# A second sample group from image rows on TensorE, and the ring tile of the MLP summed on TensorE

**Profiler page.** One profiled execution on the slowest core, in us unless ns is written; L12 is line 12 of the kernel. 1 busy time (PEld: TensorE's weight loads), 2 busy tenths in 40 slices (PEclk: granted clock), 3 DMA queues, 4 the chain that ended last, 5 costly groups with the idle time before them and its releaser, 6 DMA issues.

```text
span 8870.3 us, 85702 instructions
## 1 busy us (share of the span) xinstructions
PE 5289.1 (60%) x24752; PEld 3416.9 (39%) x24752; DVE 5566.7 (63%) x12091; ACT 2769.2 (31%) x6449; POOL 6563.5 (74%) x6898
## 2 busy tenths in 40 slices
PE   4446575556756576555665566654767556564566
PEld 2234353334533344333443344432444334342345
DVE  4666666666666666666575656665666665665555
ACT  2223232323323233222333233332323233232233
POOL 6777777777777777777777777777777777777771
PEclk7678787777877788777887778876878778776778
DMA  6333323232332323232232323332232322222220
GB/s 106 73 75 70 74 70 78 66 76 68 72 75 68 76 66 76 73 72 71 69 78 69 74 68 72 74 75 69 67 81 68 76 67 66 73 64 66 62 65 16
DMA packets 851881, 625.60 MB, mean 71 GB/s; under 512 B 551018, under 2 KB 734562, under 8 KB 851472
## 3 DMA queue, kind: packets, MB, share of 16 engines
q0 software_dynamic: 221200, 452.62, 19.0%
q1 hardware_dynamic: 629600, 167.72, 10.9%
q10 hardware_dynamic: 672, 0.24, 0.0%
HBM read 549.46 MB, written 70.57 MB: 70 GB/s over the span
## 4 chain that ended last, share of the span: by engine, by line
POOL 64%; issue 23%; PE 5%; DMA 4%; DVE 3%; ACT 1%; SPq 0%; POOLq 0%; DVEq 0%; another core or an unknown queue 0%; ACTq 0%
POOL ring L707 64%; DMA ring<-column_table,idx_r 4%; PE bank L1508 1%; PE bank L1544 1%; DVE y L1042 1%; PE bank L1517 1%; PE bank L1432 0%; PE bank L1684 0%; PE bank L1596 0%; DMA wts_r<-corner_weight 0%; DVE ring L1032 0%; PE bank L1661 0%; PE bank L1492 0%; DVE st L959 0%; PE bank L1495 0%
## 5 line engine op out<-in xcount | busy, mean ns | idle before, releaser
L707 POOL DMA_INDIRECT ring<-column_table,idx_r x6860 | 6539.9, 953 | 2128.9 <-issue 2052.9
L1032 DVE TENSOR_TENSOR ring<-ring,bank 128x4608 f32<-128x4608 f32 x196 | 970.2, 4950 | 1017.5 <-POOLq L718 1016.3
L1042 DVE TENSOR_REDUCE y<-ring 128x128 f32<-128x4608 f32 x196 | 1571.7, 8019 | 16.7 <-remote 14.6
L1489 PE MATMUL bank<-ident,xn 112*128 112x112 f32 x224 | 54.9, 400 | 1701.8 <-DVE xn L968 1701.8
L1508 PE MATMUL bank<-kT,qT 128*112 128x448 f32 (+3 forms) x1792 | 823.4, 552 | 158.4 <-DVE arena L1144 151.3
L1544 PEld LDWEIGHTS bank<-v,pT 112*112 112x112 f32 x6496 | 815.1, 181 | 258.6 <-issue 183.9
L1544 PE MATMUL bank<-v,pT 112*112 112x128 f32 x6496 | 849.8, 277 | 53.7 <-DVE pT L1177 53.6
L1144 DVE TENSOR_SCALAR_CACHE_REDUCE arena<-bank 112x448 f32<-112x448 f32 x672 | 416.4, 624 | 525.1 <-PE bank L1508 496.8
L1517 PE MATMUL bank<-ident,arena 112*112 112x112 f32 x3248 | 499.3, 275 | 394.4 <-ACT arena L828 394.2
L1489 PEld LDWEIGHTS bank<-ident,xn 112*128 112x128 f32 x224 | 37.1, 217 | 1711.0 <-issue 1711.0
L1432 PE MATMUL bank<-xflat,stripes 116*128 116x448 f32 (+1 forms) x1120 | 586.5, 649 | 110.4 <-ACT xflat L790 110.4
(11 more groups left out here) (179 smaller groups left out, 7323.2 us busy)
## 6 DMA issues: line engine op xcount, KB each, us to landing
ring<-column_table,idx_r POOLq DMA_INDIRECT x6860
xflat<-dense_rows SPq DMA_DIRECT2D x56, 406.0 KB
column_table<-proj SPq DMA_DIRECT2D x196, 112.0 KB
corner_weight<-wts_s SPq DMA_DIRECT2D x56, 252.0 KB
wts_r<-corner_weight SPq DMA_DIRECT2D x196, 72.0 KB
hT<-dense_rows SPq DMA_DIRECT2D x224, 56.0 KB
tin<-tokens SPq DMA_DIRECT2D x56, 224.0 KB, 3.0
out<-xn SPq DMA_DIRECT2D x56, 224.0 KB
```

The costliest lines, as they stand in the source:

```text
L707: pool.indirect_dma_start(ring[:, r, e * CORNERS:(e + 1) * CORNERS, :].rearrange("p s c -> p (s c)"), None, source, bass.IndirectOffsetOnA ...
L1032: dve.tensor_tensor(corners, corners, wts_p.unsqueeze(2).broadcast_to([128, GP * CORNERS, CG]), ALU.mult)\
L1042: dve.tensor_reduce(y[:, k % BLK % 2].rearrange("p (g c) -> p g c", g=G), ring[:, bass.ds(t % RING, 1)].rearrange("p o (g e) c -> p (o g) ...
```

**Old kernel.**

| | before |
|---|---|
| median of three runs | 8851.87 us |
| profiled execution | 8872.1 us, span 8870.3 us |
| GpSimd (POOL) busy | 6563.5 us, 74% |
| VectorE (DVE) busy | 5566.7 us, 63% |
| TensorE (PE) busy | 5289.1 us, 60%; weight loads 3416.9 us |
| ScalarE (ACT) busy | 2769.2 us, 31% |
| granted TensorE clock | 0.778 of full |
| chain that ended last | POOL 64%, issue 23%, PE 5%, DMA 4%, DVE 3% |

**Computes.**

```python
xp = x @ w_in + b_in
h = gelu(batch_norm(depthwise_conv3x3(x)))
offset = (h @ w_off + b_off).reshape(N, H, W, GROUP, P, 2)           # GROUP 4, P 9
mask = softmax((h @ w_msk + b_msk).reshape(N, H, W, GROUP, P), axis=-1)
samp = bilinear_sample(img, iy, ix, Hin, Win)                        # 4 corners of 32 channels
y = einsum('nghwpc,nhwgp->nhwgc', samp, mask_sm).reshape(N, H, W, C) @ w_out + b_out
x = x + gamma1 * layer_norm(y, ln1_g, ln1_b)
m = gelu(x @ w_fc1 + b_fc1) @ w_fc2 + b_fc2
x = x + gamma2 * layer_norm(m, ln2_g, ln2_b)
t = tokens(x)
t = t + attention(ln(t))
t = t + two_of_eight_experts(ln(t))
```

**Change tried.** Two samples of the 36 (the last two of group 3) come from the image rows, so each tile has 34 gathers and the ring tile is 136 corners long in place of 144. The dense part of a chunk has ten stages for five: two ahead of the attention's first transposes, two in each of the four query blocks. The turned tokens move from bank 0 to bank 5, and the first sample's `part` is kept in the second query block, the second sample added after the attention. The places are set ahead of the layer norm. The tile inside the MLP is multiplied by VectorE as before, but added up by TensorE behind fc2, with identity matmuls into bank 7, and copied to `y` by ScalarE, which also frees the ring slot; the next tile's weights are kept after that. The other tiles' reduction is cut into one of three groups and one of the last group.

```diff
-FETCHED = GP - 1
+DENSE = 2
+FETCHED = GP - DENSE
+XN_BANK = 5
+EARLY = 2
+STAGES = DENSE * (NB // 2)
...
-        ring = sb("ring", [128, RING, GP * CORNERS, CG])
+        ring = sb("ring", [128, RING, FETCHED * CORNERS, CG])
...
@@ ScalarE, mlp, hats, attention
                 if between:
                     p, _, k = between
+                    act.wait_ge(ring_summed, FIRST + 2 * s + half + 1)
+                    act.sem_inc(ring_free, 1)
+                    act.activation(y[:, k % BLK % 2], bank[7][:, 256:256 + C], ACT.Copy).then_inc(y_made, 1)
                     keep_weights(p, n, k + 1)
...
+                sample, pair = stage // (NB // 2), stage % (NB // 2)
+                if pair == 0:
+                    act.wait_ge(d_placed, FIRST + DENSE * gd + sample + 1)
+                for k in (2 * pair, 2 * pair + 1):
                     if stage:
-                        act.wait_ge(d_summed, FIRST + gd * NB + k - 1)
...
+                        act.wait_ge(d_summed, FIRST + (DENSE * gd + sample) * NB + k - 1)
+                    act.activation(hat[k % 2], place[sample], ACT.Abs, bias=dcol[0:2 * PAD, k:k + 1]).then_inc(d_distance, 1)
...
+                if now:
+                    for stage in range(EARLY):
+                        hats(gd, stage)
                 act.wait_ge(xn_turned, FIRST + g + 1)
...
                     if now:
-                        hats(gd, q)
+                        hats(gd, EARLY + 2 * q)
...
+                        if now and c == j // 2:
+                            hats(gd, EARLY + 2 * q + 1)
...
-                if now:
-                    hats(gd, NT)
@@ VectorE, sum_up, mlp, keep_part, attention
+                step.did(dve.tensor_reduce(
+                    y[:, k % BLK % 2, 0:(G - 1) * CG].rearrange("p (g c) -> p g c", g=G - 1),
+                    products[:, 0:whole].rearrange("p (g e) c -> p g c e", g=G - 1), AX.X, ALU.add))
                 dve.tensor_reduce(
...
+                    y[:, k % BLK % 2, (G - 1) * CG:], products[:, whole:].rearrange("p e c -> p c e"), AX.X, ALU.add)\
                     .then_inc(y_made, 1)
...
                 if between:
-                    tile(*between)
+                    multiply(*between)
                 dve.wait_ge(fc2_made, FIRST + s * 2 + half + 1)
...
+                    dve.tensor_tensor(part[:, f % 2], bank[0][:, 0:CH], row_wts[0], ALU.mult).then_inc(d_kept, 1)
+                else:
+                    dve.wait_ge(d_kept, FIRST + DENSE * gd + sample)
+                    step.did(dve.tensor_tensor(row_wts[sample], bank[0][:, 0:CH], row_wts[sample], ALU.mult))
+                    step.wait()
+                    dve.tensor_tensor(part[:, f % 2], part[:, f % 2], row_wts[sample], ALU.add).then_inc(d_kept, 1)
...
+                if now:
+                    set_places(dense_chunk(*now)[2])
                 dve.wait_ge(tok_in[buf], (s + h) * 16)
...
                 layer_norm(tin[:, buf], xn, NT, TT, 1e-5).then_inc(xn_made, 1)
-                if now:
-                    set_places(dense_chunk(*now)[2])
...
+                        if now and q == 1 and c == 0:
+                            keep_part(*now, 0)
@@ TensorE, mlp, sum_ring, attention
+                if between:
+                    sum_ring(s, half, *between)
+
+            def sum_ring(s, half, p, n, k):
+
+                t = p * PAIR_TILES + n * BLK + k
+                pe.wait_ge(weighted, FIRST + t + 1)
+                step = P9 * CORNERS
+                short = FETCHED * CORNERS - (G - 1) * step
+                for e in (0, *range(short, step), *range(1, short)):
+                    n_groups = G if e < short else G - 1
+                    ins = pe.matmul(bank[7][:, 256:256 + n_groups * CG], ident[:, :],
+                                    ring[:, t % RING, e:e + (n_groups - 1) * step + 1:step, :],
+                                    start=(e == 0), stop=(e == short - 1))
+                ins.then_inc(ring_summed, 1)
...
+                if now:
+                    for stage in range(EARLY):
+                        sum_columns(di, gd, stage)
                 pe.wait_ge(xn_made, FIRST + g + 1)
                 for t in range(NT):
-                    ins = pe.transpose(bank[0][:, t * TT:(t + 1) * TT], xn[:, t, :], ident[0:TT, 0:TT])
+                    ins = pe.transpose(bank[XN_BANK][:, t * TT:(t + 1) * TT], xn[:, t, :], ident[0:TT, 0:TT])
...
                     if now:
-                        sum_columns(di, gd, q)
+                        sum_columns(di, gd, EARLY + 2 * q)
...
+                        if now and c == j // 2:
+                            sum_columns(di, gd, EARLY + 2 * q + 1)
...
-                if now:
-                    sum_columns(di, gd, NT)
```

More of the change, by code:

```diff
@@ L98, in build @@
     tok_d = nc.dram_tensor("tokens", (NTOK, C), F32).ap()
-    row_d = nc.dram_tensor("dense_rows", (N * NJ, ROWS_KEPT, CH), F32).ap()
+    row_d = nc.dram_tensor("dense_rows", (N * NJ, DENSE, ROWS_KEPT, CH), F32).ap()
     ctx = ExitStack()
@@ L153, in build @@
         stripes = sb("stripes", [2 * PAD, NB, DY * CG])
-        drow = sb("drow", [TT, ROWS_KEPT, NT])
-        dtmp = sb("dtmp", [TT, 4, NT])
-        dint = sb("dint", [TT, NT], I32)
+        drow = sb("drow", [TT, DENSE, ROWS_KEPT, NT])
+        dtmp = sb("dtmp", [TT, 4, DENSE, NT])
+        dint = sb("dint", [TT, DENSE, NT], I32)
         part = sb("part", [128, 2, CH])
-        column_row, stripe_row, place, row_wts = xflat[0:2 * PAD, 0], xflat[0:2 * PAD, 1], hT[0:2 * PAD, 1], hT[:, 0]
+        rows_b = sb("rows_b", [2 * PAD, 2, CH])
+        wts_b = sb("wts_b", [128, CH])
+        rows = (xflat[0:2 * PAD], rows_b[:, :, :])
+        place = (hT[0:2 * PAD, 1], rows_b[:, 0])
+        row_wts = (hT[:, 0], wts_b[:, :])
         hats2 = xflat[0:2 * PAD].rearrange("p a n -> p (a n)")
         hat = (xflat[0:2 * PAD, 0], xflat[0:2 * PAD, 1])
-        ring = sb("ring", [128, RING, GP * CORNERS, CG])
+        ring = sb("ring", [128, RING, FETCHED * CORNERS, CG])
         x0 = ring[0:TT].rearrange("p r e c -> p (r e c)")[:, 0:NJ * NT * C]\
@@ L271, in build @@
         y_made = sem("y_made")
+        ring_summed = sem("ring_summed")
         y_turned = sem("y_turned")
@@ L508, in store_rows @@
                 with nc.allow_non_contiguous_dma("one value of a token"):
-                    sp.dma_start(row_d[i * NJ + j].rearrange("q (t p) -> p q t", p=TT), drow[:, :, :])\
+                    sp.dma_start(row_d[i * NJ + j].rearrange("k q (t p) -> p (k q) t", p=TT),
+                                 drow.rearrange("p k q t -> p (k q) t"))\
                         .then_inc(d_rows_out, 16)
@@ L516, in load_stripes @@
                     sp.sem_inc(passed, 1)
-                sp.wait_ge(d_kept, FIRST + i * NJ)
+                sp.wait_ge(d_kept, FIRST + DENSE * i * NJ)
                 sp.sem_inc(passed, 1)
@@ L529, in load_rows @@
                 p, f = fronts_done(fronts)
-                sp.wait_ge(d_kept, FIRST + gd)
+                sp.wait_ge(d_kept, FIRST + DENSE * gd)
                 sp.sem_inc(passed, 1)
@@ L537, in load_rows @@
                 sp.sem_inc(passed, 1)
[L538 to L541, removed]
+                for k in range(DENSE):
+                    sp.dma_start(rows[k].rearrange("p a n -> p (a n)"),
+                                 row_d[gd, k, 0:2].rearrange("a n -> (a n)").partition_broadcast(2 * PAD))\
                         .then_inc(d_rows_in, 16)
+                    for dy in range(DY):
+                        sp.dma_start(row_wts[k][dy * CG:(dy + 1) * CG], row_d[gd, k, 2 + dy].partition_broadcast(CG))\
+                            .then_inc(d_rows_in, 16)
             def dense(now):
@@ L777, in mlp @@
                     p, _, k = between
+                    act.wait_ge(ring_summed, FIRST + 2 * s + half + 1)
+                    act.sem_inc(ring_free, 1)
+                    act.activation(y[:, k % BLK % 2], bank[7][:, 256:256 + C], ACT.Copy).then_inc(y_made, 1)
                     keep_weights(p, n, k + 1)
             def hats(gd, stage):
-                ks = (2 * stage, 2 * stage + 1)
-                for k in ks:
+                sample, pair = stage // (NB // 2), stage % (NB // 2)
+                if pair == 0:
+                    act.wait_ge(d_placed, FIRST + DENSE * gd + sample + 1)
+                for k in (2 * pair, 2 * pair + 1):
                     if stage:
-                        act.wait_ge(d_summed, FIRST + gd * NB + k - 1)
[L786 to L789, removed]
+                        act.wait_ge(d_summed, FIRST + (DENSE * gd + sample) * NB + k - 1)
+                    act.activation(hat[k % 2], place[sample], ACT.Abs, bias=dcol[0:2 * PAD, k:k + 1]).then_inc(d_distance, 1)
+                act.wait_ge(d_distance, FIRST + DENSE * gd * NB + 2 * stage + 2)
                 act.activation(hats2, hats2, ACT.Relu, bias=dcol[0:2 * PAD, NB:NB + 1], scale=-1.0)\
@@ L793, in dense @@
             def dense(now):
```

(91 more changed lines are left out.)

**Estimate beforehand.** GpSimd's gathers were taken to bound the kernel: 8852 - 245 = 8607 us at best. About 14 us of added work per chunk against 18 of slack left about half the 245 won: 8720 us, range 8605 to 8920.

**After the run.** Slower: a run takes 1.9% more time than it did.

The changed kernel takes 9026.11 us (median of 8 runs, 9001.26 to 9051.76) against 8851.01 us: ratio 1.0193, 95% interval 1.0178 to 1.0207. It is slower by 175 us.

The account below looks back on a forecast made before the run.

Parts of the forecast that it names:

- the comparison of that order with GpSimd: Per chunk: other engines at 157 - 18 + 14 = 153 us, GpSimd at 149 us, so about half of 245 us won.
- The gathers' price: On GpSimd: one gather fewer in each of 196 tiles, at 1.2526 us each, 245 us in all.
- The pace that the chain was set against: Kernel before, per chunk of 448 tokens: 3.5 tiles, about 157 us.
- 18 us that VectorE waited for GpSimd: Slack of the other engines: 1016.3 us of waits, about 5.2 us per tile, some 18 us per chunk.
- 8 fewer: GpSimd after the change: asks for 8 us fewer per chunk, 149 us.
- the prediction's own chain of 153 us: Other engines per chunk after the change: 157 - 18 + 14 = 153 us.
- The dense stages: Second sample's five stages per chunk, through ScalarE and TensorE: about 3.7 us each, 18 us unoverlapped, 10 estimated exposed.
- 3 less 2 for VectorE's work: VectorE per chunk: earlier places and second row product add about 3 us; shorter products and reductions give back about 2.
- The room that the prediction saw ahead of the attention: TensorE's wait for normalized tokens, 1701.8 us over 56 chunks, partly GpSimd's lateness: two stages move into it.
- The sum on TensorE: MLP's tile: VectorE loses an 8.0 us reduction, TensorE gains 36 identity matmuls, 10.5 us behind fc2; counted plus 3 us.
- The way to the slower side that the prediction named: No stage overlaps, chain grows 24 us to 163 per chunk, GpSimd waits for ring slots: about 9,150 us; slower 0.24.

**Why the prediction was wrong.**

The main cause: the second dense sample lengthens the fixed order of TensorE, ScalarE and VectorE by 17 us per chunk, and that order, not GpSimd, now sets the time. Two kernels were run with GpSimd's limit taken away: 24 gathers per tile, zeros for the other corners, all else unchanged. Then the kernel before needs 137.9 us per chunk over 49 chunks and the changed one 155.6; with all its gathers, the kernel before had a pace of 153.5. The 245 us of gathers that were saved lie off the path: the changed kernel with 24 gathers, where GpSimd idles for 2815.7 us, still took 8992 us. With the sum of the MLP's tile put back on VectorE and the two dense samples kept, the kernel took 8960.7 us, still 0.95% above the kernel before on the same chip (8877.7). So much is shown. The step that failed is the comparison of that order with GpSimd: the prediction set 153 us per chunk against 157, and it was 155.6 to 156.1 against 153.5.

**The gathers' price was right, and its use was not.** 196 x 1.25 us did leave GpSimd's work. It could have become time only as far as the other engines kept up.

**The pace that the chain was set against was too long.** The prediction took 157 us per chunk for the kernel before, subtracted 18 us that VectorE waited for GpSimd, and had 139 us for the chain of the other engines. Without GpSimd's limit that chain took 137.9. But the pace over 49 chunks was 153.5 us, which is what the gathers give: 3.5 tiles x 35 x 1.2526 = 153.4. The prediction names no source for the 157; it is near the whole time divided by the chunks, 8852 / 56 = 158, which has the start and the tail in it. That 139 came out close is partly luck: 153.5 - 18 would have been 135.5, so a pace that was 3.5 us too long and a slack that was over 2 us too large (15.6 us were there) offset each other. The same slip made GpSimd ask for "8 fewer" us per chunk; one gather in each of 3.5 tiles is 4.4 us.

Nor does the sum give the forecast. From 157 to 153 is 4 us per chunk, 224 us over 56 chunks, which is most of the 245 and not half: the sum ends at 8628 us, and 8720 does not follow from it. Set against 153.5, the prediction's own chain of 153 us saves 0.5 us per chunk, 28 us in all. This step alone is 196 of the 398 us between 8628 and 9026.

**The dense stages were under-priced, above all in TensorE's time.** The prediction priced five stages at 18 us, took 10 as exposed, and added 3 less 2 for VectorE's work: 11. With 24 gathers, the changed kernel took 156.2 us per chunk (15th to 42nd) and the kernel before with only the sum moved 139.4: the second sample and what came with it cost 16.8 us, of which 6.7 lie ahead of the attention, 7.1 in its query blocks and 3.0 behind them. A matmul of a stage was priced as one record of 0.65 us, but each is two records (1120 records for 560 matmuls before). TensorE's busy time for the two matmuls of a stage was 2.09 us on average before (586.5 / 280) and 2.31 after (1294.2 / 560), not 1.3. That is 12.6 us more of matmuls per chunk where the prediction had 6.5. It shows on the chain that ended last, too. The lines of that chain, first of the kernel before with the sum moved (span 8011.9 us, dense matmuls in L1439) and then of the changed kernel (span 8989.9 us, L1477), both with 24 gathers:

```profile
PE bank L1530 8%; PE bank L1566 7%; PE bank L1706 6%; PE bank L1499 5%; PE bank L1618 5%; PE bank L1439 5%; PE bank L1683 5%; PE bank L1539 4%; DVE y L1048 4%; PE bank L1479 3%; PE bank L1484 3%; DMA tin<-tokens 2%; DMA tokens<-z 2%; ACT arena L833 1%; PE bank L1704 1%
```

```profile
PE bank L1477 13%; PE bank L1571 7%; PE bank L1607 6%; PE bank L1659 5%; PE bank L1747 4%; PE bank L1537 4%; PE bank L1580 4%; PE bank L1724 4%; ACT xflat L804 3%; DVE ring L1051 3%; ACT xflat L806 3%; PE bank L1517 2%; PE bank L1522 2%; SPq L534 2%; ACT arena L847 2%
```

From 5% to 13% of the span (5.3% and 13.2% to one more place) is some 13 to 14 us per chunk. This is a reading of the chain, not a test: no run left the second sample's matmuls out.

The room that the prediction saw ahead of the attention, TensorE's 1701.8 us of waiting for the normalized tokens, was not room for these stages. Part of it was GpSimd's lateness, as the prediction said: in the kernel before with 24 gathers the wait was 1040.9 us, and with the sum moved as well 682.5. The rest was not free. The timeline of the changed kernel around one such place shows it, first TensorE, then VectorE (start us, us, instruction, count, idle before; L1531 is the sum of the MLP's tile, L1471 the two early stages, L1546 the transposes, L1134 the first sample's place, L986 the last normalized tokens):

```profile
2619.47 8.20 PE L1531 MATMUL bank<-ring,ident 128*128 128x128 f32 x72
2636.96 3.32 PE L1471 MATMUL bank<-xflat,stripes 116*128 116x448 f32 x4 [9.28 <-ACT xflat L805]
2642.11 3.35 PE L1471 MATMUL bank<-xflat,stripes 116*128 116x448 f32 x4 [1.83 <-ACT xflat L805]
2645.26 0.95 PE L1546 MATMUL bank<-ident,xn 112*128 112x112 f32 x4
```

```profile
2628.40 4.69 DVE L1050 TENSOR_TENSOR ring<-ring,bank 128x4352 f32<-128x4352 f32 x1 [2.48 <-ACT bank L769]
...
2633.85 0.63 DVE L1134 SCALAR_TENSOR_TENSOR hT<-xflat 116x448 f32<-116x448 f32 x1
...
2639.07 0.33 DVE L986 TENSOR_SCALAR xn<-tin,mv,nwt 112x128 f32<-112x128 f32 x1
```

TensorE idles for 9.28 us, but the stages need the places, which VectorE makes only after its product, the first sample's at 2634.5. The tokens are ready at 2639.4, 4.9 us later; the two stages hold TensorE until 2645.3, so here the transposes come 5.9 us late. What had looked like idle time was time in which VectorE had not yet made what either user needs. The Trainium skill, "TensorE: Matmul & The Clock Gate", section "Step-by-step: what each phase is for", says that matmuls stay in program order and only weight loads are pulled ahead; the trace agrees, with 5.9 us between ready tokens and their transposes.

Nor do the stages hide in the query blocks. Each goes from ScalarE to TensorE and back, since the pair of hats is one buffer. With ScalarE's half of the second sample left out and its matmuls kept (24 gathers), 3.9 us per chunk came back (8762 us); some 13 of the 17 us remained. Moving the two early stages behind the first scores (24 gathers) won 5.0 us ahead of the attention and lost 8.0 after it (9198 us), so that was no free stretch either.

The loads of the second sample's rows and row weights were not in the sum at all. VectorE waited for them once per image, 83.1 us in all after the start, or 1.7 us per chunk, where before it waited for none there. How much of this is lost time no run took apart.

**The sum on TensorE was priced too high.** The prediction counted plus 3 us per chunk. Alone, without GpSimd's limit, it costs 54 us in all, 1.2 us per chunk; in the changed kernel, putting it back on VectorE brought the pace over 49 chunks from 156.1 to 154.1 us, about 2 (measured on two chips). Its 72 matmul records ran in 8.20 us, not 10.5, and VectorE waited 2.5 us for the weights at the place above.

**The start was left out.** The first two chunks' dense samples run in the open, with no attention beside them. The first ten stages, from the first distance to the end of the last ramp, took 46 us (233.95 to 280.28) where five had taken 20 (199.28 to 219.34), and the second set 46 for 23. That is 49 of the 97 us by which the first attention starts later. In the stretches around them VectorE waited 39.6 us for the loads of the rows where it had waited 22.0; no run took the rest apart.

The way to the slower side that the prediction named, no overlap, a chain longer than GpSimd's pace and GpSimd waiting for ring slots (401.2 us, 28.8 before), is near to what happened, at 156 us per chunk where it said 163. It had the stages too cheap and hid too little of them: by an estimate with the measured matmul time a stage is 0.66 x 2 + 1.04 + 2.31 = 4.7 us and five are 23, of which 16.8 us were exposed.

**What to carry to other kernels.**

Work taken from the engine that limits counts only down to the next limit, so measure that limit before: starve the first one of work, as with 24 gathers here, and read the pace that is left (137.9 us against 153.5). Compare it with the pace of the steady stretch, not with the whole time divided by the chunks. Price added work by the engine's busy time for a whole unit of it, not by the mean of one record. An engine's idle time is room only for work whose inputs exist by then: trace what the new work waits for, and whether the old work behind it in the same queue is ready earlier.

**What was not expected of the hardware.**

A higher mean clock did not mean that the added matmuls ran fast. TensorE's granted clock rose from 0.778 to 0.816 over the span, yet the dense matmuls' mean record went from 649 to 707 ns. The two stretches around the early stages of the chunk shown above tell where (window, us, then busy us and count of PE, PEld, DVE, ACT and POOL, clock, DMA share, GB/s):

```profile
2628.00:2636.90 8.90, 0.00 (x0) 0.00 (x0) 8.30 (x17) 2.53 (x5) 6.78 (x7) 0.69 0.53 148
2636.90:2645.30 8.40, 6.51 (x9) 2.60 (x10) 8.16 (x12) 2.38 (x3) 6.27 (x8) 0.50 0.16 50
```

TensorE ran no matmul for 8.9 us, and the stages after it ran at a granted clock of 0.50, which is 1.2 of 2.4 GHz. Four records took 3.32 us there. In a query block of the same chunk they took 1.77:

```profile
2685.53 1.77 PE L1471 MATMUL bank<-xflat,stripes 116*128 116x448 f32 x4 [1.18 <-ACT xflat L805]
```

That chunk is not an exception. In the trace, 149 of the changed kernel's 560 stages ran at 0.50 throughout and took 3.32 us on average, 320 ran at the full clock and took 1.76; before, 29 of 280 ran at 0.50.

The float32 matmuls show as two records each: 1120 for 560 in the kernel before. The Trainium skill, "FP8 and Floating Point Precision", section "TensorE Precision Notes", gives four passes through the array for true float32; the trace shows two records, and no run here shows what each holds.
